# A decoder layer on one core: a column-by-column block inverse, and the first expert's weights loaded and split earlier

**Trace summary.** How to read it: one execution, slowest core, us unless ns; L and a number is a source line. 1 busy time by engine, 2 the same in 40 slices (tenths; PEclk the granted TensorE clock), 3 DMA queues, 4 the chain that set the end, 5 groups by cost and what they waited for, 6 DMA issues and landing times.

```text
span 1039.1 us, 15122 instructions
## 1 busy us (share of the span) xinstructions
PE 862.5 (83%) x5676; PEld 666.4 (64%) x5676; DVE 539.4 (52%) x942; ACT 336.0 (32%) x538; POOL 211.9 (20%) x301
## 2 busy tenths in 40 slices
PE   5977668831689998899744799999999999999995
PEld 2544334531456555565324688998989999999985
DVE  4686538990225444444547875264264742228371
ACT  3340003400123223332334673153153621126361
POOL 0313170000401220122123042122132321112221
PEclk9997889955568879878966899999999999999998
DMA  5716669107845465663047986055065641018360
GB/s 188 248 51 194 203 155 373 65 0 200 249 138 135 142 189 150 192 198 100 25 156 245 298 304 237 30 185 199 30 203 173 231 155 34 30 30 267 120 211 23
DMA packets 97507, 165.12 MB, mean 159 GB/s; under 512 B 33455, under 2 KB 66223, under 8 KB 97323
## 3 DMA queue, kind: packets, MB, share of 16 engines
q1 hardware_dynamic: 90650, 149.33, 45.5%
q0 software_dynamic: 5936, 14.95, 4.6%
q10 hardware_dynamic: 864, 0.10, 0.1%
HBM read 130.09 MB, written 37.14 MB: 161 GB/s over the span
## 4 chain that ended last, share of the span: by engine, by line
PE 53%; DVE 20%; DMA 13%; issue 5%; ACT 5%; SPq 2%; POOLq 0%; POOL 0%; DVEq 0%; ACTq 0%
PE PS L508 49%; DMA ST<-in_GU 6%; DVE TU L1060 3%; DVE GWL L1204 3%; DVE MI L1064 3%; DMA AB<-Ad 3%; ACT GWH L922 2%; DVE BB L1033 2%; SPq L288 1%; PE PS L750 1%; DVE kT L1006 1%; PE PS L684 1%; DVE BC L1160 1%; ACT TR L870 1%; DMA al<-in_alpha 1%
## 5 line engine op out<-in xcount | busy, mean ns | idle before, releaser
L508 PE MATMUL PS<-GWH,XTH 128*128 128x384 f32 (+1 forms) x576 | 192.2, 334 | 7.4 <-DVE XTL L1199 5.5
L508 PE MATMUL PS<-GWH,XTL 128*128 128x384 f32 (+1 forms) x576 | 188.1, 327 | 0.0
L508 PE MATMUL PS<-GWL,XTH 128*128 128x384 f32 (+1 forms) x576 | 187.7, 326 | 0.0
L508 PEld LDWEIGHTS PS<-GWH,XTH 128*128 128x128 f32 x576 | 111.0, 193 | 11.2 <-issue 10.8
L508 PEld LDWEIGHTS PS<-GWL,XTH 128*128 128x128 f32 x576 | 111.2, 193 | 0.4
L1204 DVE TENSOR_TENSOR GWL<-ST,GWH 128x1536 fp32r<-128x1536 f32 (+1 forms) x64 | 102.1, 1624 | 17.7 <-ACT GWH L922 17.2
L508 PEld LDWEIGHTS PS<-GWH,XTL 128*128 128x128 f32 x576 | 110.6, 192 | 0.0
L1216 DVE TENSOR_TENSOR HH<-HH,PS 128x384 f32<-128x384 f32 x72 | 37.3, 518 | 126.1 <-ACT HH L929 125.0
L922 ACT ACTIVATE GWH<-ST 128x1536 fp32r<-128x1536 f32 (+1 forms) x64 | 86.9, 1380 | 24.4 <-DMA ST<-in_GU 24.2
L929 ACT ACTIVATE HH<-PS 128x384 f32<-128x384 f32 x72 | 33.3, 462 | 186.1 <-PE PS L508 180.4
L508 PE MATMUL PS<-DWH,HTH 128*128 128x512 f32 x198 | 81.3, 411 | 2.4 <-DVE HTL L1209 2.3
(11 more groups left out here) (213 smaller groups left out, 1403.6 us busy)
## 6 DMA issues: line engine op xcount, KB each, us to landing
ST<-in_GU SPq DMA_DIRECT2D x48, 768.0 KB, 6.6
ST<-in_DN SPq DMA_DIRECT2D x24, 768.0 KB, 6.1
XGd<-ZR SPq DMA_DIRECT2D x38, 390.0 KB, 9.7
CT<-in_ctxT SPq DMA_DIRECT2D x8, 1444.0 KB, 11.4
CN<-in_ctx SPq DMA_DIRECT2D x8, 1280.0 KB
ST<-in_GU SPq DMA_DIRECT2D x16, 512.0 KB, 5.4
AB<-Ad SPq DMA_DIRECT2D x8, 625.0 KB
Ed<-EB SPq DMA_DIRECT2D x8, 625.0 KB
```

Source lines behind the costliest of these rows:

```text
L508: return pe.matmul(o, l, r, start=start, stop=stop)
```

**Old kernel.**

| | before |
|---|---|
| median of 3 runs | 1037.66 us (1036.63 to 1042.9) |
| the profiled execution, its time | 1040.74 us |
| the profiled execution, its span | 1039.1 us |
| PE busy | 862.5 us, 83% of the span |
| DVE busy | 539.4 us, 52% |
| ACT busy | 336.0 us, 32% |
| chain that ended last | PE 53%, DVE 20%, DMA 13%, issue 5%, ACT 5% |

**Computes.**

```python
x = x + attn(layernorm(x))            # q, k, v: projection, silu, 4-tap convolution, silu; 16 heads of 32
# per head and batch, over the 100 tokens, with gates a and b:
#   S_new = a*S - a*b*outer(S k, k) + b*outer(v, k);   o = q S_new
x = x + cross_attention(layernorm(x), ctx, ctx, mask)   # 722 context rows per batch
x = x + alpha * mixture(layernorm(x))  # 8 experts of width 1408, the best 2 of 8 for each token
```

**Change tried.** The inverse is built column by column: for each of 35 columns one product of a column of the inverse with a row of `DG`, and one subtraction from all columns behind it; for columns 0 to 31 all three blocks are worked at a width of 36, for the last three only the third block. There is no transposed copy of `DG`. The finished columns are transposed by TensorE, four at a time, and ScalarE writes them to `MT`, which now holds all batches; the store to HBM and the read back are gone. The decay rows are scanned in place, in three buffers instead of two pairs. The store of a coupling matrix leaves out what lies below the blocks' rows. Couplings and decays of the first batches are read while the inverse runs. The last quarter of the queries' convolution and the queries' norms move into step 0 of the loop. The first expert's weights are read once the last solve is done, and their first five pieces are split in steps 8 and 9. Several buffers (`PR`, `PT`, `RR`) become single, and the weights lie in one tile for each piece.

```diff
     BLK = [(0, 0, 32), (1, 32, 32), (2, 64, T - 64)]
     NB = len(BLK)
     LAST = BLK[NB - 1][2]
-    CUT = 16
+    NE = 3
+    MT_STEPS = LAST // 4
+    CPL = H * (BLK[1][2] + BLK[2][2])
...
-        SQq = at("SQq", [P, KC, B, T], after_b + size([P, KC, B, T]))
-
-        AB = [place(cur, f"AB{p}", [T, H * T]) for p in (0, 1)]
-        DI = [place(cur, f"DI{p}", [T, H, T]) for p in (0, 1)]
-        EB = [place(cur, f"EB{p}", [T, H, T]) for p in (0, 1)]
-        Wk = at("Wk", [P, KC, D], cur[0])
-        gT = at("gT", [32, B, T], cur[0] + size([P, KC, D]))
-        Wab = at("Wab", [P, KC, 32], cur[0] + size([P, KC, D]) + size([32, B, T]))
...
-        ZR = place(cur, "ZR", [P, ROWS // P * XW // ZPARTS])
 
         cur = [after_b]
+        MT = place(cur, "MT", [T, B * H, LAST])
...
+        EE = [place(cur, f"EE{p}", [T, H, T]) for p in (0, 1)]
+        CWq = at("CWq", [P, KC - 1, TAPS, P], cur[0] - size([T, H * T]))
+        CWl = at("CWl", [P, TAPS, P], later_phases - size([P, TAPS, P]))
+        tap_mats = [[CWv[:, c] for c in range(KC)], [CWq[:, c] for c in range(KC - 1)] + [CWl[:]]]
+        assert size([P, KC - 1, TAPS, P]) <= size([T, H * T])
+        RR = place(cur, "RR", [T, D])
+        TU = at("TU", [P, NB * 18 * 18], after_c - size([P, NB * 18 * 18]))
...
+        CN.append(place(cur, "CN1", [P, len(S2T), D]))
         bo_b = place(cur, "bo_b", [T, D])
         nw_b = place(cur, "nw_b", [T, D])
         Wr = place(cur, "Wr", [P, KC, E])
...
-        PT = [place(cur, f"PT{p}", [P, len(S2T), T]) for p in (0, 1)]
-        YN = [place(cur, f"YN{p}", [T, D]) for p in (0, 1)]
-        NT = place(cur, "NT", [P, KC, T])
 
         cur = [later_phases]
-        GWH = place(cur, "GWH", [P, KC, 2 * HID], F32R)
-        GWL = place(cur, "GWL", [P, KC, 2 * HID], F32R)
+        ST = [place(cur, f"ST{n}", [P, 4 * 384]) for n in range(SLOTS)]
+        GWH, GWL = [], []
+        for c, (o, w) in enumerate(CH):
+            for half in (0, 1):
+                GWH.append(place(cur, f"GWH{2 * c + half}", [P, KC, w], F32R))
+                GWL.append(place(cur, f"GWL{2 * c + half}", [P, KC, w], F32R))
+                if 2 * c + half < EARLY:
+                    assert cur[0] <= solved
...
             zero_rows(range(Z_EARLY))
 
-            def diagonal_blocks(b):
-                sp.wait_ge(S(f"bd_out{b % 2}"), 16 * (b // 2 + 1))
-                for i, s0, w in BLK:
...
+            def diagonal_blocks(b, blocks):
+                sp.wait_ge(S(f"bd_out{b % 2}"), 16 * NB * (b // 2 + 1))
+                for i, s0, w in blocks:
+                    sp.dma_start(DG[b * H:(b + 1) * H, i, 0:w, 0:w], diag_block(b, i, s0, w)).then_inc(S("dg_in"), 16)
 
             for b in range(B):
                 p = b % 2
                 sp.wait_ge(S("e_done"), b + 1)
-                sp.dma_start(Ed[b], EB[p][:]).then_inc(S(f"ed_out{p}"), 16)
-                if b + 2 < B:
-                    decay_rows(b + 2)
+                sp.dma_start(Ed[b], EB[b % NE][:].rearrange("r (h t) -> r h t", h=H)).then_inc(S(f"ed_out{b % NE}"), 16)
                 sp.wait_ge(S("bb_done"), b + 1)
-                sp.dma_start(Bd[b], BB[p][:]).then_inc(S(f"bd_out{p}"), 16)
+                for i, s0, w in BLK:
+                    sp.dma_start(Bd[b, s0:s0 + w, H * s0:], BB[p][s0:s0 + w, H * s0:]).then_inc(S(f"bd_out{p}"), 16)
                 if b:
-                    diagonal_blocks(b - 1)
-            diagonal_blocks(B - 1)
+                    diagonal_blocks(b - 1, BLK)
+                if b + NE < B:
+                    sp.wait_ge(S(f"ed_out{b % NE}"), 16 * (b // NE + 1))
+                    decay_rows(b + NE)
+            diagonal_blocks(B - 1, BLK[0:2])
...
-            sp.wait_ge(S("mi_done"), 1)
-            sp.dma_start(Md[:], MI[:]).then_inc(S("md_out"), 16)
-            sp.wait_ge(S("vt_ev"), B)
-            sp.wait_ge(S("ns_pe"), 1)
-            sp.wait_ge(S("md_out"), 16)
-
-            def inverses(b):
-                for i, s0, w in BLK:
-                    m = Md[b * H:(b + 1) * H, i, 0:w, 0:w]
-                    sp.dma_start(MT[b % 2][s0:s0 + w, :, 0:w], m.rearrange("h r s -> r h s")).then_inc(S(f"mt_in{b % 2}"), 16)
...
+            for n in range(NE):
+                sp.wait_ge(S(f"ed_out{n}"), 16 * len(range(n, B, NE)))
+            sp.wait_ge(S("bd_out0"), 16 * NB * B // 2)
+            sp.wait_ge(S("bd_out1"), 16 * NB * B // 2)
+            sp.wait_ge(S("dg_in"), 16 * NB * B)
+            couplings(0)
+            couplings(1)
+            decays(0)
+            sp.dma_start(al[:], alpha.partition_broadcast(T)).then_inc(S("al_in"), 16)
+            sp.wait_ge(S("cv_pe"), 8 + 2 * (KC - 1))
+            decays(1)
+            sp.wait_ge(S("vt_pe"), B)
+            values(0)
+            sp.wait_ge(S("mt_pe"), MT_STEPS)
...
+
+            sp.wait_ge(S("wo_pe"), B)
+            sp.wait_ge(S("wm_done"), WM_STEPS * B)
+            sp.wait_ge(S("ot_ev"), B)
             for e in range(E):
...
                     if before_it >= 0:
                         sp.wait_ge(S("lo_done"), before_it + 1)
+                    if e == 0 and n == SLOTS + 2:
+                        residual(B - 2)
+                        residual(B - 1)
                     sp.dma_start(raw, src).then_inc(S(f"w_in{n % SLOTS}"), 16)
             sp.wait_ge(S("moe_end"), 1)
...
             for b in range(B):
+                if b == 2:
+                    pool.wait_ge(S("pk_pe"), 2 * KC)
+                    pool.wait_ge(S("ad_out"), 16)
+                    pool.wait_ge(S("gtok_pe"), 1)
+                    pool.memset(DG[:, 0:NB - 1, :, 32:LAST], 0.0).then_inc(S("mi_one"), 1)
+                    own(pool.memset(MI[:], 0.0))
+                    for i, s0, w in BLK:
+                        pool.memset(MI[:].rearrange("p s a -> p (s a)")[:, s0:s0 + (T + 1) * (w - 1) + 1:T + 1], 1.0).then_inc(S("mi_one"), 1)
...
+            pool.wait_ge(S("small_in"), 16 * 4)
+            pool.wait_ge(S("pj_pe"), 8)
+            tap_matrices(tap_mats[0], 2)
+            pool.wait_ge(S("bb_done"), B)
+            pool.wait_ge(S("dg_in"), 16 * NB * B)
+            pool.wait_ge(S("bd_out0"), 16 * NB * B // 2)
+            pool.wait_ge(S("bd_out1"), 16 * NB * B // 2)
+            tap_matrices(tap_mats[1], 1)
             pool.wait_ge(S("cw_in"), 48)
...
+                if n >= 2:
+                    pe.wait_ge(S("mt_ev"), n - 1)
+                for s in range(4 * n, 4 * n + 4):
+                    pe.wait_ge(S("mi_col"), max(s, 1))
+                    last = pe.transpose(PS[4 + n % 2][0:T, (s % 4) * P:(s % 4 + 1) * P], MI[:, s, :], ident[:])
+                last.then_inc(S("mt_pe"), 1)
+            pe.wait_ge(S("mt_ev"), MT_STEPS)
+            pe.wait_ge(S("vt_ev"), B)
+
+            def query_norms():
+                pe.wait_ge(S("sq_act"), KC)
...
-                    pe.wait_ge(S(f"mt_in{p}"), 16 * NB * (b // 2 + 1))
                 for h in range(H):
-                    rhs = RR[p][s0:s0 + w, h * DH:(h + 1) * DH] if i else Vt[0:w, b, h * DH:(h + 1) * DH]
-                    last = mm(bank(b, 0)[s0:s0 + w, h * DH:(h + 1) * DH], MT[p][s0:s0 + w, h, 0:w], rhs, True, True)
+                    rhs = RR[s0:s0 + w, h * DH:(h + 1) * DH] if i else Vt[0:w, b, h * DH:(h + 1) * DH]
+                    last = mm(bank(b, 0)[s0:s0 + w, h * DH:(h + 1) * DH], MT[s0:s0 + w, b * H + h, 0:w], rhs, True, True)
                 last.then_inc(S("u_pe"), 1)
 
             def scores(b, steps):
...
                     block_of_u(a, *BLK[0])
+                if t == 0:
+                    convolve(1, PBq, PS[4:8], [KC - 1], [0])
                 if crossing:
...
+                    query_norms()
+                    pe.wait_ge(S("wo_in"), 16)
                 if routing:
...
-            act.wait_ge(S("dg_in"), 16 * NB * B)
-            for n0, lo, hi in ((0, 0, CUT), (0, CUT, 32), (NB - 1, 32, LAST)):
-                act.activation(DT[:, n0:, lo:hi, 0:hi], DG[:, n0:, 0:hi, lo:hi].rearrange("p i r s -> p i s r"), ACT.Copy).then_inc(S("dt_set"), 1)
-            convolved(0, vT, PS[0:4])
-            convolved(1, qT, PS[4:8])
+            act.wait_ge(S(f"bd_out{(B - 1) % 2}"), 16 * NB * B // 2)
+            i, s0, w = BLK[-1]
+            act.dma_start(DG[(B - 1) * H:, i, 0:w, 0:w], diag_block(B - 1, i, s0, w)).then_inc(S("dg_in"), 16)
+            convolved(0, vT, PS[0:4], range(KC))
...
+                squared(c)
+            for n in range(MT_STEPS):
+                act.wait_ge(S("mt_pe"), n + 1)
+                act.activation(MT[:, :, 4 * n:4 * n + 4].rearrange("t b s -> t s b"),
+                               PS[4 + n % 2][0:T, :].rearrange("t (s b) -> t s b", s=4), ACT.Copy).then_inc(S("mt_ev"), 1)
 
...
+                    act.wait_ge(S("wo_pe"), B)
+                    weights_high(0, 0)
+                    weights_high(0, 1)
+                if t == B + 1:
+                    for n in range(2, EARLY):
+                        weights_high(0, n)
                 if solving:
...
```

(215 more changed lines are left out.)

104 lines of the change are left out of this document (25 added, 79 removed).

**After the run.** Run time went down by 3.2%.

| | before | after |
|---|---|---|
| median | 1037.49 us (1036.63 to 1042.9, 4 runs) | 1005.5 us (1003.74 to 1007.96, 4 runs) |
| ratio after / before | | 0.9683, 95% interval 0.9644 to 0.9722 |
| the profiled execution, its span | 1039.1 us | 1003.4 us |

What follows compares the result with a forecast made beforehand. Two stretches before the steady expert phase were taken as bound by something other than TensorE, the first by the wait for the inverse. About 26 us there plus about 14 from early weights, together about 40, gave 998 us, range 976 to 1020.

Steps and rivals of the forecast that it cites:

- The inverse: VectorE's inverse before TensorE's first solve: two passes over 22,906 values and 70 operations, some 62 us instead of 76, gain 14.
- The fear that short, strided inner runs cost double: Strongest way to the other side: the inverse's new products cost VectorE twice as much a value, 48 us more, about 1046 us.
- The round trip through HBM: Between inverse and first solve: store and read back, 12 us, become one transposition and one evacuation, some 2 us; gain 10.
- The stage that makes the couplings: Ahead of the inverse: should change by only a few us, apart from the dropped copy of the blocks, about 1.6 us.
- Step 0: First step of the loop, 36.4 us before: loses waits for loads, takes in a convolution and the norms, left even.
- The early weights: Transfers start at the last solve's end, about 502.5 us, not 533.97; about 14 of TensorE's 29 idle us (541 to 660) return.

**Why the prediction was right in sum, and wrong in three of its terms.**

I forecast 998 us, 976 to 1020; 1005.5 was measured. The main cause was named rightly: TensorE's first solve waits for VectorE's inverse of the diagonal blocks, and it came 35.3 us earlier (211.45 us instead of 246.79). That the end follows it is shown: with each product of the inverse done twice, the first solve came 30.6 us later and the kernel took 1036.2 us, 30.7 more.

Point by point:

- **The inverse, forecast 14 us of gain: right.** 75.9 us became 62.2. Two passes over 22,906 values, at the price that the old operations showed for each value, and 70 operations gave some 62 us. The fear that short, strided inner runs cost double did not come true: 972 values took 1.17 us.
- **The round trip through HBM, forecast 10 us: right.** The 12.0 us from the end of the inverse to the first solve became 1.7, since TensorE transposes each column when it is done and only the last group is left at the end.
- **"The stage that makes the couplings should change by only a few us": wrong by about 10.** From the first coupling operation to the start of the inverse it took 73.4 us instead of 86.7. I saw three buffers with one more wait and took them for even. What I missed is the order in the queue: before, each load of decay rows was issued right behind a store of 640,000 bytes; now it goes ahead of it. With the store put back ahead of the load, three buffers kept, the stage took 8.6 us longer, all of it scans waiting for rows (22.3 us instead of 13.7), and the kernel took 1015.8 us instead of 1005.5. The Trainium skill, "DMA: Bandwidth & Descriptors", section "Queues, rings and completion order", says that an engine takes the descriptors of a ring in order. The trace agrees: from issue to scan the loads that a scan waited for took 9.2 to 13.0 us before the change and 9.8 to 12.3 with the store put back ahead, against 6.4 to 7.9 with the load ahead. The landing records show it too: with the store put back, a store issued at 123.88 us landed its last part at 130.76, and ten of the eleven parts of the load issued at 124.35 landed from 131.63 to 134.07. For the third buffer 1.3 us of the waits are left (22.3 us against 23.6 before the change). Another 3.3 us of this stage lie behind the last coupling operation, where the transposed copy, 1.6 us in the sum, is gone; the smaller store of the couplings and the last block's load from another queue changed there as well, and no run separates them.
- **Step 0 left even: 4 us too good.** It took 40.4 us instead of 36.4. Its waits for loads are gone, but the queries' norms, 10.8 us of TensorE that had run beside the inverse, now stand on its path with the last quarter of the convolution.
- **The early weights, forecast 14 us: too large by more than half.** From the last normalised rows to the end the trace shows 505.9 us before and 502.3 after; without early weights, all else changed, 508.7, and the kernel took 1012.5 us. So they are worth 4 to 6 us by the traces; by the medians it is 7.0, by the ratios to the kernel before 3.0, with intervals that overlap. I had counted TensorE's idle time of a stretch of 119 us as if an early start could fill it. It fills only the first tile, 39.4 us to 31.4. The next tile takes 30.7 us with and 30.8 without: by the program there are four buffers again and one copy of the down weights, which is split only when the tile's output is done, so the pace of the loads returns. And 3.2 us are lost ahead of the first tile, whose first product comes 28.1 us after the last normalised rows instead of 24.8: between those rows and the first tile's own low half VectorE now splits six pieces, 9.1 us, where it split four, 6.8 us, and the read of the tile itself comes 7.8 us later: 4.6 us because GpSimd's scatter of the last rows into expert order stretched beside three of these splits, 3.2 because its rows then took longer to land. VectorE's splits ended 0.3 us before the tile was there, so either would have held the first product, and how much each costs by itself stays open.

Nor was it the early start of the transfers that brought the gain. With the transfers early and all splits late, the end came 507.4 us after the last normalised rows, about as without early weights. In all three kernels that split early it came 500.8 to 502.3 us after, in all three that split late, the kernel before among them, 505.9 to 508.7. The first tile's output came 57.7 to 60.1 us after those rows in the first three, 63.7 to 64.7 in the others.

The two errors outside the early weights partly cancel: 9 us more than forecast up to the first solve, 4 less in step 0. With 10 us less from the weights, the sum of the trace is 35.7 us against the 40 that I forecast, and the medians differ by 32.0. That the sum came so near is in part luck: the couplings' stage, which I had put at a few us, made up for most of what the early weights lacked.

**What to carry to other kernels.**

Where a chain waits for a load, look at what was issued in the same queue just ahead of it: a store that nobody waits for can go behind. Count a prefetch by what gives its buffers back and by the first stretch that it can fill, not by the idle time of the whole region. And price a rewritten loop by values and operations from its old rows: that term came within 0.6 us here.

**What the runs showed of the hardware that was not expected.**

GpSimd's scatter of the last batch's rows stretched while VectorE split weights. VectorE ran three splits from 509.88 us on, for 5.09 us. From the timeline of the kernel after, GpSimd's scatter of the same time and the read of the first tile that waits for it:

```profile
510.27 5.57 POOL L466 DMA_INDIRECT XGd<-XN,gi  x1 [9.10 <-DVE XN L1176]
...
523.44 0.62 POOL L489 DMA_DIRECT2D XG<-XGd  x1 [5.76 <-DMA XGd<-XN,gi]
```

The same two operations of GpSimd without early weights:

```profile
511.53 1.00 POOL L463 DMA_INDIRECT XGd<-XN,gi  x1 [9.10 <-DVE XN L1165]
...
516.93 0.62 POOL L486 DMA_DIRECT2D XG<-XGd  x1 [2.56 <-DMA XGd<-XN,gi]
```

The scatter took 5.57 us instead of 1.00 and ended 0.9 us after the last of the three splits. All three kernels with early splits show 5.57 us here, all three with late ones, the kernel before among them, about 1.0; one of the latter has the early transfers, so it is not the transfers. The read of the first tile then came 22.3 us after the last normalised rows instead of 14.5. Of these 7.8 us the stretched scatter accounts for 4.6; the other 3.2 lie between the end of the second scatter and the read, 6.3 us instead of 3.1, and their cause is open. Beside VectorE's own splits, which ended at 528.05 us, the late tile cost only 0.3 us more, but without the two additional splits it would have held the first product just as long.

The Trainium skill, "SBUF — State Buffer", section "Who interferes with whom", says that a VectorE instruction with two SBUF inputs contends with a GpSimd instruction that reads SBUF. The trace agrees, if it is the scatter's row numbers, which lie in SBUF, that GpSimd reads; no run here separates that. How long GpSimd waits differs. The scatter waited until the last of three splits that stood back to back, but the store of a tile's output, also indirect, did not wait for the last of four:

```profile
562.06 6.23 DVE L1145 TENSOR_TENSOR DWL<-ST,DWH 128x1536 fp32r<-128x1536 f32 x4 [0.69 <-ACT DWH L926]
562.32 2.42 POOL L524 DMA_INDIRECT out<-YS,g_idx  x1 [24.66 <-DVE YS L1281]
```

It took 2.42 us, where others of these stores take 1.04, and ended at 564.74 us, 0.9 us after the first split (563.82), with three still to run. What decides between the two is open.
